# An index operation ahead of every second gather on GpSimd, in a recommendation model's kernel

## The chip, the core and the metric

The kernel runs on one core of a Trainium2 chip. A core has a matrix engine (TensorE, PE in the profile), three engines for elementwise work (VectorE or DVE, ScalarE or ACT, GpSimd or POOL) and a queue that issues plain loads and stores (SyncE, SP). Each engine works through its own list of instructions; they meet only at semaphores, which one engine raises and another waits for. Weight loads of TensorE (PEld) overlap its matmuls. The metric is the device time of one execution in microseconds.

## The reference

There are 1024 samples with 32 features each, a table of 1000 rows of 64 numbers for every feature, and three dense layers:

```python
e = emb_tables[jnp.arange(F)[None, :], x]          # 1024 x 32 x 64
gram = jnp.einsum('bid,bjd->bij', e, e)            # 32 x 32 per sample
iu, ju = jnp.triu_indices(F, k=1)
cross = gram[:, iu, ju]                            # 496 per sample
h = jnp.concatenate([e.reshape(B, F * D), cross], axis=1)
h = jax.nn.relu(h @ W1 + b1)                       # 2544 -> 1024
h = jax.nn.relu(h @ W2 + b2)                       # 1024 -> 512
logits = h @ W3 + b3                               # 512 -> 1000
return jax.nn.sigmoid(logits)
```

All is float32.

## The kernel before, in words

The samples are worked through in four blocks of 256, each as two halves of 128. A sample's 32 embeddings form 16 *tiles* of two features, 128 numbers each. A tile comes into the kernel in one of two ways. Most are **gathered**: GpSimd issues an indirect DMA (L428) that fetches, for one half of the block and one feature, 128 rows of 64 numbers into `emb`; a tile takes four gathers. The last five tiles of block 0 and the last one of the later blocks are **looked up** (`LOOKED_UP`): VectorE compares the indices with a counter (`hot`, L641) and TensorE multiplies the table with these one-hot columns (L730). So block 0 gathers 11 tiles, each later block 15: 44 gathers and then three times 60.

A gathered pair of tiles is transposed by TensorE (the step `tr`, L720), which waits for the eight gathers of the pair. ScalarE copies the result out of PSUM (`xhi`, L450, waits for `s_t`), VectorE takes the rest (`xlo`, L572), and ScalarE writes a second arrangement `z` (L458) from which TensorE makes the Gram product (the steps `gram` and `rest`, L752). Layer 1 is a sum over 16 tiles and 4 chunks of cross terms (steps `emb` and `pair`, L683 to L685): each product is split in three, so that each weight chunk must first be split by ScalarE (L446, or L444 for a table) and VectorE (L566, L563) into two parts. Layers 2 and 3 (steps `l2`, L676 to L678, and `l3`) run one block behind, beside the next block's layer 1. ScalarE takes layer 2's result out at L507 and the transposed layer 1 at L499.

One list, written out by hand in `schedule()`, sets the order of the steps; each engine walks through it and waits at semaphores. `s_used` counts the finished steps of TensorE that use a weight chunk; ScalarE waits for it before it overwrites a chunk's place, and before it reads a result that such a step leaves.

GpSimd's list is short: two index operations (iota, L407 and L408), one copy, then the 224 gathers in order of block and tile, with no other wait than for buffers. `emb` has two buffers, one for even and one for odd blocks; `released_by` names for a pair of tiles the step of TensorE after which its gathers may start. The first eight gathers of block 1 wait for nothing and follow those of block 0; the next wait for the Gram product of block 0, as those of the later blocks do for theirs.

Of the kernel before, what the change touches and what calls it, by code (L numbers as in the profile page):

```python
# [4 lines left out]
P = 128  # L5
# [136 lines left out]
def released_by(n, m):  # L142

    if n == 0 or (n, m) == (1, 0):
        return None
    if m == 0:
        return ("l2", n - 2, 3)
    done = (("gram", 0), ("emb", 0, 9), ("pair", 0, 1), ("emb", 1, 15), ("emb", 1, 1), ("l2", 0, 1), ("l2", 0, 2)) if n == 1 else \
        (("gram", n - 1), ("emb", n - 1, 11), ("emb", n - 1, 14), ("pair", n - 1, 3), ("emb", n, 1), ("l2", n - 1, 1),
         ("l2", n - 1, 2))  # L150
    return done[m - 1]


def recsys_kernel(nc, x, xt, tables, w1, w2, b2, w3, b3, ident_in, out):

    fp32, fp32r, i32 = mybir.dt.float32, mybir.dt.float32r, mybir.dt.int32
# [20 lines left out]
    def used_after(*item):  # L177

        return STEP[item] + 1
# [13 lines left out]
    with ctx:  # L193
        def sb(name, shape, dt):
            return ctx.enter_context(nc.sbuf_tensor(name, shape, dt))
# [4 lines left out]
        def sem(name):  # L200
            return ctx.enter_context(nc.semaphore(name))
# [9 lines left out]
        vals = sb("vals", [P, VC], fp32)  # L211
        xb = sb("xb", [P, 2, 2, NB], i32)
        hot = sb("hot", [P, 2, VC, NB], fp32r)
        emb = sb("emb", [P, 2, GT, BT, 2 * D], fp32)
        xhi = sb("xhi", [P, XRING, NB], fp32r)
        xlo = sb("xlo", [P, XRING, NB], fp32r)
# [25 lines left out]
        s_vals = sem("s_vals")  # L242
        s_xb = [sem(f"s_xb{i}") for i in range(2)]
        s_hot = sem("s_hot")
        s_emb = [[sem(f"s_emb{i}_{m}") for m in range((GT + 1) // 2)] for i in range(2)]
        s_raw = [sem(f"s_raw{r}") for r in range(RAWS)]
        s_whi = sem("s_whi")
# [85 lines left out]
        def _(sp):  # L333
# [15 lines left out]
            def load_x(i):  # L349
                if i >= len(LOOKED):  # L350
                    return
                _, n, k = LOOKED[i]
                if i >= 2:
                    sp.wait_ge(s_hot, VC * (i - 1))
                src = bass.AP(tensor=xt.tensor, offset=2 * k * B + n * NB, ap=[[0, P], [B, 2], [1, NB]])
                sp.dma_start(xb[:, i % 2, :, :], src).then_inc(s_xb[i % 2], 16)
# [48 lines left out]
        @block.gpsimd  # L405
        def _(pool):
            nc.gpsimd.iota(offs[:], [[0, BLOCKS * BT], [V, F]], base=0, channel_multiplier=0).then_inc(s_offs, 1)  # L407
            nc.gpsimd.iota(vali[:], [[1, VC]], base=0, channel_multiplier=VC).then_inc(s_vali, 1)  # L408
            pool.wait_ge(s_vali, 1)
            nc.gpsimd.tensor_copy(vals[:], vali[:]).then_inc(s_vals, 1)  # L410

            gathers = [(n, k, t, f) for n in range(BLOCKS) for k in range(GATHERED[n])
                       for t in range(BT) for f in range(2)]
            for g, (n, k, t, f) in enumerate(gathers):
                if (k % 2, t, f) == (0, 0, 0) and released_by(n, k // 2) is not None:
                    done = released_by(n, k // 2)
                    if done[0] == "gram":
                        pool.wait_ge(s_gram, GROUPS * (done[1] + 1))
                    else:
                        pool.wait_ge(s_used, used_after(*done))  # L420
                m = k // 2
                if g == 0:
                    pool.wait_ge(s_idx, 1)
                if (n, k, t, f) == (1, 0, 0, 0):
                    pool.wait_ge(s_idx, 2)
                if n >= 2 and (k % 2, t, f) == (0, 0, 0) and ("tr", n - 2, m) in TR:
                    pool.wait_ge(s_t, TR["tr", n - 2, m] + 1)
                nc.gpsimd.indirect_dma_start(  # L428
                    emb[:, n % 2, k, t, f * D:(f + 1) * D], None, tables,
                    bass.IndirectOffsetOnAxis(ap=idx[:, BT * n + t, 2 * k + f:2 * k + f + 1], axis=0),  # L430
                ).then_inc(s_emb[n % 2][m], 16)
# [455 lines left out]
```

## Time and profile before

| what | us |
|---|---|
| runs without a profile | 491.26, 499.67, 503.8 (median 499.67) |
| the profiled execution, its own time | 497.0 |
| its span, first to last instruction | 495.2 |
| busy: TensorE | 399.4 (81%) |
| busy: VectorE | 270.8 (55%) |
| busy: ScalarE | 247.3 (50%) |
| busy: GpSimd, 224 gathers of 1057 ns mean | 237.6 (48%) |

The span is one execution on the chip; times in rows count from its first instruction. "Idle before" is the time that an engine stood before an instruction, and behind the arrow stands what ended it: another engine's instruction, a DMA, "issue" where the profile shows nothing, or "remote" where a semaphore came from nothing that the profile can name. TensorE's granted clock is given as a share of its full 2.4 GHz.

### The profile page before, as it was taken

The page shows a single profiled execution, that of the slowest core. Times are in us where ns is not written, and L with a number is a line of the kernel's source. Part 1 is how long each engine was busy: PE and PEld are TensorE (multiplying, and loading weights), DVE is VectorE, ACT ScalarE, POOL GpSimd, SP SyncE. Part 2 cuts the span into 40 slices and gives each one's busy share as a digit, 9 for nine tenths or more (in the row PEclk, how much of TensorE's full clock was granted, in tenths as well). Part 3 has the DMA queues.
Part 4 walks back from the last instruction along what each step waited for, and adds up shares of the span by engine and source line. Part 5 has one row for each costly group of instructions (what it writes and reads, how often), then busy time and mean ns, then how long its engine had stood idle before and what let it go on. Part 6 is the DMA issues. An engine that isn't in the chain of part 4 may idle for free.

```text
span 495.2 us, 7422 instructions
## 1 busy us (share of the span) xinstructions
PE 399.4 (81%) x2864; PEld 329.4 (67%) x2864; DVE 270.8 (55%) x465; ACT 247.3 (50%) x400; POOL 237.6 (48%) x231
## 2 busy tenths in 40 slices
PE   0554027889996698969988997899988979999996
PEld 0443016668775597758866985688866967778795
DVE  5723025977673353578636543577726545756562
ACT  2420023676382454675537645763737537854652
POOL 6777760003877666506777666218765670000000
PEclk9797556998999899989998998989998998999999
DMA  7642113563984355456865653549757463658432
GB/s 242 214 131 69 27 28 109 186 195 113 283 270 149 106 172 168 149 169 197 265 196 172 209 166 103 170 128 282 263 156 228 150 179 111 207 187 276 154 101 83
DMA packets 33618, 83.68 MB, mean 169 GB/s; under 512 B 6640, under 2 KB 12976, under 8 KB 33072
## 3 DMA queue, kind: packets, MB, share of 16 engines
q1 hardware_dynamic: 26416, 75.86, 47.5%
q0 software_dynamic: 7168, 7.35, 6.8%
q8 instruction: 23, 0.38, 0.3%
q14 instruction: 11, 0.09, 0.1%
HBM read 74.90 MB, written 8.29 MB: 168 GB/s over the span
## 4 chain that ended last, share of the span: by engine, by line
PE 61%; issue 15%; ACT 8%; DVE 7%; another core or an unknown queue 5%; DMA 2%; SPq 1%; DVEq 0%; ACTq 0%
PE h1p L683 13%; PE h1p L685 12%; PE h1p L684 12%; PE misc L752 4%; ACT wsplit L446 3%; PE misc L676 3%; PE misc L678 3%; ACT z L458 3%; PE misc L677 3%; DVE wsplit L566 2%; PE misc L683 2%; PE misc L685 2%; PE misc L684 2%; PE misc L730 2%
## 5 line engine op out<-in xcount | busy, mean ns | idle before, releaser
L428 POOL DMA_INDIRECT emb<-tables_dram,idx x224 | 236.7, 1057 | 170.5 <-PE misc L752 82.9
L566 DVE TENSOR_TENSOR wsplit<-wraw,wsplit 128x512 fp32r<-128x512 f32 (+1 forms) x224 | 144.3, 687 | 85.4 <-ACT wsplit L446 52.6
L446 ACT CAST wsplit<-wraw 128x1024 fp32r<-128x1024 f32 (+1 forms) x112 | 117.0, 1048 | 53.5 <-PE h1p L685 20.8
L683 PE MATMUL h1p<-wsplit,xhi 128*128 128x512 f32 x256 | 110.9, 433 | 14.0 <-DVE xlo L578 5.0
L684 PE MATMUL h1p<-wsplit,xlo 128*128 128x512 f32 x256 | 106.9, 417 | 3.4 <-issue 3.3
L685 PE MATMUL h1p<-wsplit,xhi 128*128 128x512 f32 x256 | 106.3, 415 | 3.4 <-issue 3.4
L683 PEld LDWEIGHTS h1p<-wsplit,xhi 128*128 128x128 f32 x256 | 51.8, 202 | 29.2 <-issue 18.4
L685 PEld LDWEIGHTS h1p<-wsplit,xhi 128*128 128x128 f32 x256 | 51.5, 201 | 17.2 <-issue 4.8
L684 PEld LDWEIGHTS h1p<-wsplit,xlo 128*128 128x128 f32 x256 | 51.6, 202 | 13.9 <-issue 3.8
L458 ACT COPY z<-misc 64x256 f32<-64x256 f32 (+1 forms) x120 | 46.2, 385 | 19.1 <-DVE xlo L572 10.6
L730 PE MATMUL misc<-hot,wsplit 128*128 128x256 f32 x128 | 21.4, 312 | 41.2 <-issue 28.2
L730 PEld LDWEIGHTS misc<-hot,wsplit 128*128 128x128 f32 x128 | 19.2, 211 | 43.5 <-issue 28.9
L572 DVE TENSOR_TENSOR xlo<-misc,xhi 128x512 fp32r<-128x512 f32 (+1 forms) x30 | 19.6, 652 | 48.8 <-issue 32.6
L450 ACT CAST xhi<-misc 128x512 fp32r<-128x512 f32 (+1 forms) x30 | 16.8, 558 | 57.0 <-issue 40.1
L676 PE MATMUL misc<-h1hi,wsplit 128*128 128x256 f32 x128 | 37.1, 290 | 0.7 <-issue 0.7
L678 PE MATMUL misc<-h1hi,wsplit 128*128 128x256 f32 x128 | 36.8, 288 | 0.0
L677 PE MATMUL misc<-h1lo,wsplit 128*128 128x256 f32 x128 | 36.6, 286 | 0.0
L641 DVE TENSOR_SCALAR hot<-xb,vals 128x512 fp32r<-128x512 int32 x64 | 27.0, 484 | 3.4 <-DMA xb<-xt_dram 3.3
L752 PE MATMUL misc<-z 64*64 64x64 f32 x1024 | 20.0, 243 | 9.9 <-ACT z L458 9.9
L752 PEld LDWEIGHTS misc<-z 64*64 64x64 f32 x1024 | 18.8, 157 | 13.0 <-ACT z L458 11.6
L683 PE MATMUL misc<-wsplit,h2hi 128*128 128x500 f32 x64 | 26.0, 407 | 1.4 <-issue 1.3
L683 PE MATMUL h1p<-wsplit,gchi 128*128 128x512 f32 x64 | 25.6, 400 | 0.9 <-issue 0.9
(48 smaller groups left out, 460.3 us busy)
## 6 DMA issues: line engine op xcount, KB each, us to landing
wraw<-w_dram SPq DMA_DIRECT2D x96, 512.0 KB
wraw<-w_dram SPq DMA_DIRECT2D x16, 500.0 KB
wraw<-tables_dram SPq DMA_DIRECT2D x8, 512.0 KB
gram_scratch<-dg SPq DMA_DIRECT2D x4, 1024.0 KB
out_dram<-res SPq DMA_DIRECT2D x16, 250.0 KB
emb<-tables_dram,idx POOLq DMA_INDIRECT x224
xb<-xt_dram SPq DMA_DIRECT2D x8, 256.0 KB
gc<-gram_scratch SPq DMA_DIRECT2D x16, 64.0 KB
```

Of the source, the lines that this page charges most:

```text
L428: nc.gpsimd.indirect_dma_start(emb[:, n % 2, k, t, f * D:(f + 1) * D], None, tables, bass.IndirectOffsetOnAxis(ap=idx[:, BT * n + t, 2 * k ...
L446: nc.scalar.copy(whi(u % RING, w), wraw[:, u % RAWS, 0:w]).then_inc(s_whi, 1)
L458: last = nc.scalar.copy(z_of(n, m, odd, t), by_quad(n, m, odd, t))
L566: last = nc.vector.tensor_tensor(wlo(u % RING)[:, part], wraw[:, u % RAWS, part], whi(u % RING)[:, part].bitcast(fp32), ALU.subtract)
L676: nc.tensor.matmul(dst, whi(slot)[:, cols], hi, start=start, stop=False, skip_group_check=True)
L677: nc.tensor.matmul(dst, whi(slot)[:, cols], lo, start=False, stop=False, skip_group_check=True)
L678: return nc.tensor.matmul(dst, wlo(slot)[:, cols], hi, start=False, stop=stop, skip_group_check=True)
L683: nc.tensor.matmul(dst, hi, whi(slot)[:, cols], start=start, stop=False, skip_group_check=True)
L684: nc.tensor.matmul(dst, lo, whi(slot)[:, cols], start=False, stop=False, skip_group_check=True)
L685: return nc.tensor.matmul(dst, hi, wlo(slot)[:, cols], start=False, stop=stop, skip_group_check=True)
L730: last = nc.tensor.matmul(misc[:, i % 2, NB * f:NB * (f + 1)], wsplit[:, slot, P * (VC * f + c):P * (VC * f + c + 1)], hot[:, f, c, :], st ...
L752: last = nc.tensor.matmul(misc[D * h:D * (h + 1), 2 * (g % 2) + t, D * q:D * (q + 1)], zq, zq, start=True, stop=True)
```

## The change

Ahead of each gather of a tile's first feature, except the very first, GpSimd runs an iota that writes 256 integers in each partition to a buffer `gap` that nobody reads, and waits until it has finished. A tile half has two gathers, one for each feature, so the iota stands between every two pairs of gathers: 111 times in all, in every block. Nothing else is altered; with the new lines, the gather's line is L435 and the new iota's L426.

```diff
--- before.py
+++ after.py
@@ -211,6 +211,7 @@
         vals = sb("vals", [P, VC], fp32)
         xb = sb("xb", [P, 2, 2, NB], i32)
         hot = sb("hot", [P, 2, VC, NB], fp32r)
+        gap = sb("gap", [P, 256], i32)
         emb = sb("emb", [P, 2, GT, BT, 2 * D], fp32)
         xhi = sb("xhi", [P, XRING, NB], fp32r)
         xlo = sb("xlo", [P, XRING, NB], fp32r)
@@ -242,6 +243,7 @@
         s_vals = sem("s_vals")
         s_xb = [sem(f"s_xb{i}") for i in range(2)]
         s_hot = sem("s_hot")
+        s_gap = sem("s_gap")
         s_emb = [[sem(f"s_emb{i}_{m}") for m in range((GT + 1) // 2)] for i in range(2)]
         s_raw = [sem(f"s_raw{r}") for r in range(RAWS)]
         s_whi = sem("s_whi")
@@ -411,6 +413,7 @@
 
             gathers = [(n, k, t, f) for n in range(BLOCKS) for k in range(GATHERED[n])
                        for t in range(BT) for f in range(2)]
+            gaps = 0
             for g, (n, k, t, f) in enumerate(gathers):
                 if (k % 2, t, f) == (0, 0, 0) and released_by(n, k // 2) is not None:
                     done = released_by(n, k // 2)
@@ -418,6 +421,10 @@
                         pool.wait_ge(s_gram, GROUPS * (done[1] + 1))
                     else:
                         pool.wait_ge(s_used, used_after(*done))
+                if g > 0 and f == 0:
+                    gaps += 1
+                    nc.gpsimd.iota(gap[:], [[1, 256]], base=0, channel_multiplier=0).then_inc(s_gap, 1)
+                    pool.wait_ge(s_gap, gaps)
                 m = k // 2
                 if g == 0:
                     pool.wait_ge(s_idx, 1)
```

On GpSimd, the engine with the new instructions, the program's rows from the two old index operations on stand like this before the change (in brackets the semaphores that a row waits for):

```order
L407 IOTA offs 128x256
L408 IOTA vali 128x8
L410 CAST vals<-vali 128x8 [waits s_vali]
L428 DMA emb<-tables_dram,idx 128x64 [waits s_idx]
L428 DMA emb<-tables_dram,idx 128x64 x43
L428 DMA emb<-tables_dram,idx 128x64 [waits s_idx]
```

and like this after it:

```order
L409 IOTA offs 128x256
L410 IOTA vali 128x8
L412 CAST vals<-vali 128x8 [waits s_vali]
L435 DMA emb<-tables_dram,idx 128x64 [waits s_idx]
L435 DMA emb<-tables_dram,idx 128x64
L426 IOTA gap 128x256
L435 DMA emb<-tables_dram,idx 128x64 [waits s_gap]
```

The 44 gathers of block 0 stood in one row without a wait among them; now every second one waits for the iota just ahead of it. The lists of the other engines hold the same instructions in the same order.

## Rows read from the trace of the kernel before

**Rows 1.** The page, busy tenths of the engines in 40 equal slices.

```profile
PE   0554027889996698969988997899988979999996
...
POOL 6777760003877666506777666218765670000000
```

**Rows 2.** The page, shares of the chain that ended last.

```profile
PE 61%; issue 15%; ACT 8%; DVE 7%; another core or an unknown queue 5%; DMA 2%; SPq 1%; DVEq 0%; ACTq 0%
```

**Rows 3.** Order of time, TensorE: start, length (us), instructions, [idle before, its releaser].

```profile
20.32 1.09 PE L720 MATMUL misc<-ident,emb 128*128 128x128 f32 x4 [5.36 <-DMA emb<-tables_dram,idx]
...
30.79 0.60 PE L720 MATMUL misc<-ident,emb 128*128 128x128 f32 x4
...
71.43 1.22 PE L730 MATMUL misc<-hot,wsplit 128*128 128x256 f32 x4 [20.30 <-issue]
...
91.05 0.60 PE L720 MATMUL misc<-ident,emb 128*128 128x128 f32 x4
...
101.59 0.60 PE L720 MATMUL misc<-ident,emb 128*128 128x128 f32 x4
...
105.11 0.38 PE L720 MATMUL misc<-ident,emb 128*128 128x128 f32 x2
...
110.20 3.03 PE L752 MATMUL misc<-z 64*64 64x64 f32 x128 [1.91 <-ACT z L458]
...
295.13 0.28 PE L678 MATMUL misc<-h1hi,wsplit 128*128 128x256 f32 x1
...
313.72 0.38 PE L720 MATMUL misc<-ident,emb 128*128 128x128 f32 x2
...
322.70 3.61 PE L752 MATMUL misc<-z 64*64 64x64 f32 x128 [2.98 <-ACT z L458]
```

**Rows 4.** Order of time, ScalarE.

```profile
35.70 1.04 ACT L446 CAST wsplit<-wraw 128x1024 fp32r<-128x1024 f32 x1
69.67 0.59 ACT L450 CAST xhi<-misc 128x512 fp32r<-128x512 f32 x1 [32.93 <-issue]
...
303.52 0.84 ACT L507 ACTIVATE h2f<-misc,b2s 128x256 f32<-128x256 f32 x2 [4.71 <-remote]
```

**Rows 5.** Stretches: busy us and instructions by engine, granted clock, DMA share, GB/s.

```profile
core 0: us, PE busy (x) PEld busy (x) DVE busy (x) ACT busy (x) POOL busy (x), PEclk, DMA share, GB/s
28.00:72.20 44.20, 10.97 (x45) 8.66 (x44) 8.33 (x19) 4.54 (x9) 33.83 (x35) 0.67 0.21 55
119.20:149.00 29.80, 28.92 (x134) 23.57 (x133) 21.29 (x39) 18.16 (x27) 23.70 (x21) 1.00 0.87 264
```

**Rows 6.** Order of time, GpSimd.

```profile
0.84 0.35 POOL L407 IOTA offs<- 128x256 int32 x1 [0.40 <-POOLq L880]
1.15 0.12 POOL L408 IOTA vali<- 128x8 int32 x1
1.34 0.19 POOL L410 CAST vals<-vali 128x8 f32<-128x8 int32 x1
...
14.71 0.94 POOL L428 DMA_INDIRECT emb<-tables_dram,idx  x1 [0.30 <-issue]
...
61.12 0.94 POOL L428 DMA_INDIRECT emb<-tables_dram,idx  x1 [0.30 <-issue]
...
71.09 1.10 POOL L428 DMA_INDIRECT emb<-tables_dram,idx  x1 [0.30 <-issue]
...
224.83 0.94 POOL L428 DMA_INDIRECT emb<-tables_dram,idx  x1 [17.93 <-PE misc L752]
...
261.36 1.44 POOL L428 DMA_INDIRECT emb<-tables_dram,idx  x1 [2.43 <-remote]
...
300.65 0.94 POOL L428 DMA_INDIRECT emb<-tables_dram,idx  x1 [0.30 <-issue]
```

**Rows 7.** Waits: engine, line and whom it waited for, us in total, times, longest.

```profile
POOL emb L428 <- issue: 63.4, 208, 0.3
...
ACT h2f L507 <- remote: 25.9, 5, 7.3
```

## The prediction

> **What bounds the kernel now.** I read the busy shares by slice first. TensorE shows mostly 8 or 9 tenths from the ninth slice (99 us) on, but 0 and 2 in the fifth and sixth, where GpSimd shows 7 and 6 [rows 1]. GpSimd stays well below full, so no engine's sum is the bound; 15% of the chain that ended last is "issue", time for which the profile shows no waiting at all [rows 2]. The next view is therefore the order of time in the worst stretch.
>
> TensorE's transposes of the second gathered pair of tiles end at 31.39 us (30.79 + 0.60) [rows 3]. ScalarE's next step needs only the semaphore of those transposes (its wait is on s_t). ScalarE was idle from 36.74, yet that copy starts at 69.67: 32.93 us of idle with the result long there [rows 4]. TensorE itself stands, in the midst of its one-hot matmuls, for 20.30 us with nothing named that it waits for [rows 3]. In this stretch GpSimd did nothing but gathers, 35 of them, with the DMA engines at a share of 0.21 and TensorE's granted clock at 0.67 [rows 5]. So neither data nor DMA bandwidth was short. What was late is the word from TensorE that it had finished.
>
> The same shows later. TensorE's last layer-2 matmul before the transposes of 295.25 ends by 295.41 [rows 3]; ScalarE's copy of that layer's result starts at 303.52, after 4.71 us of idle whose releaser the profile cannot name ("remote") [rows 4]. The gathers ahead of it ended at 301.59 (300.65 + 0.94) [rows 6]. Summed, ScalarE stood 25.9 us in five such places ahead of L507 alone [rows 7]. In the last seven slices, without gathers, TensorE shows six times 9 and then the end [rows 1]. My reading, so far an inference: **while GpSimd issues gathers back to back, TensorE's signals (and in the end its own issue) are held up; a stop of GpSimd lets them through within about 2 us.** In the stretch 119.2 to 149.0 the signals came mostly on time, though gathers ran there too, with the DMA share at 0.87. There a gather took 23.70 / 21 = 1.13 us, against 33.83 / 35 = 0.97 in the bad stretch [rows 5]: VectorE was busy, GpSimd was held back now and then, and that leaves holes. In the bad stretch VectorE stands still, so GpSimd runs at full rate and the jam keeps itself alive.
>
> **What is added.** An iota of 256 columns and a wait for its own completion stand ahead of every pair of gathers but the first: 112 pairs, 111 iotas. Nothing is removed or moved, and the other engines' order is the same. The price of one pause: the iota itself 0.35 us, taken from the one of the same shape at 0.84 [rows 6]. The wake-up after its semaphore is some 0.07 us: the second iota ended by 1.27, and the cast that waits for it began at 1.34 [rows 6]. Ahead of every gather 0.3 us pass anyway ("issue", 63.4 us in 208) [rows 7], and do so still; whether the iota needs as much after a gather, or none, no row shows. So a pause costs 0.42 to 0.72 us; I take the middle, 0.57. Behind each wait are queued only gathers; who waits for those is TensorE's transposes.
>
> **First block.** The 44th gather, the last that block 0 needs, starts at 61.12 and ends at 62.06 [rows 6]. Ahead of it stand 21 pauses: 21 x 0.57 = 12.0, so 74.0. If the jam is gone, VectorE works beside the last 26 of them, and each takes 1.13 in place of 0.97 [rows 5]: 26 x 0.16 = 4.2, so 78.2. The landing: the eighth gather ended at 15.65 (14.71 + 0.94) and the transposes that wait for it began at 20.32 [rows 3, 6], 4.7 us at a busy time; the other bound is 0. I take 2, so the last transposes of the block can start at 80.2. From them to the Gram product it was 110.20 - 105.11 = 5.1 us [rows 3]; the Gram product then starts at 85.3, against 110.20: **24.9 us earlier**. TensorE's own path would allow more: two transposes stand 10.54 us apart where no gathers ran (91.05, 101.59) [rows 3]; from 30.8 on, three such steps, 3.5 to the last transposes and 5.1 to the Gram product give 71. So GpSimd becomes the limit of block 0, and signals that are still a little late, by up to 14 us in all, cost nothing there. With 0.42 a pause the gain is 28.1, with 0.72 it is 21.8.
>
> **Later blocks.** Between one block's Gram product and the last transposes of the next, 52 gathers run. In block 2 they run from 224.83 to 301.59 [rows 6], 76.8 us, of which three waits for buffers, the first of them 2.43 [rows 6], took 5.6 where 0.3 each is usual: 4.7 off, 72.1 us of gathering (71.1 and 71.3 in blocks 1 and 3, by the same count). With 26 pauses of 0.57 it is some 71.5 + 14.8 = 86.3; the waits for buffers vanish, since GpSimd now comes late to each. With 2 for landing, the last transposes of the block can start 88.3 us after the first of these gathers. Now they start 88.9 us after it (313.72 against 224.83) [rows 3, 6], and 86.8 and 88.7 in the other two. So GpSimd takes up all that the punctual signals save: 0.6 - 1.5 + 0.4 = -0.5, **about nothing**. With 0.42 a pause the three gain 11, with 0.72 they lose 12. After these transposes TensorE waits 2.98 us ahead of the Gram product for ScalarE [rows 3], itself late for the same reason (3.92 us in block 1); the next block's first gathers still run there, so I count half: **3.5**.
>
> The last block's tail holds no gather and stays. Sum: 24.9 - 0.5 + 3.5 = 27.9 us. From the profiled execution's 497.0 (span 495.2, 1.8 around it) this gives 469.1. The median of the runs is 2.7 above that execution, so **471.8; I say 471**. With the cheap pause 28.1 + 11 + 7 = 46, or 453; with the dear one 21.8 - 12 + 0 = 10, or 490. That is the likeliest case's own range.
>
> **Two rules beside the rows.** The share of the DMA engines was 0.21 where the signals were worst and 0.87 where they were mostly on time [rows 5]. The Trainium skill, "DMA: Bandwidth & Descriptors", section "Issuing engines are not separate DMA queues", has all DMAs run on the same 16 engines and interleave, whoever issues them. If that sharing were the cause, a pause of GpSimd would free nothing and the first rival's time would come; the rows speak against it. The gather's 0.97 and 1.13 us [rows 5] show VectorE's hand on GpSimd. The skill's "GPSIMD Engine Reference", section "Specifications", has GpSimd share its SBUF interfaces with VectorE; by that the iota, too, would stretch where VectorE works. Stretched like a gather, its 0.35 becomes 0.41, and 21 pauses cost 1.2 us more: inside the range.
>
> **Rivals.** *The pause is too short* (0.22). ScalarE went on some 2 us after a gather run's end (301.59 to 303.52) [rows 4, 6], and a pause gives only 0.42 to 0.72 us; if signals need a real stop, the jam lasts until the gathers end, and those end later. In block 0 all 52 gathers of the first run end with the last at 71.09 + 1.10 [rows 6], with 25 pauses 14.3 us later, and everything behind goes with it. In each later block the gather run ends 10 us later; charged half to whole, that is 15 to 30. Sum 29 to 44: 529 to 544, slower; 530 is my figure. It decides as soon as TensorE's signals wait for an empty GpSimd and not for their share. For it speaks the 20.30 us of nothing [rows 3], although GpSimd had 0.3 us between gathers all along.
>
> *Half cured* (0.18). Signals come sooner but block 0 still loses half its 33 us, with the Gram product at some 97 (a gain of 13), and the dear pause takes 12 back from the later blocks: 499, no change. Here also falls the case that the iota does not separate the gathers at all, for want of any real gap, and its cost lies under the waits for buffers.
>
> *The forecast* has the rest, 0.6: in the stretch 119.2 to 149.0 TensorE was busy 28.92 of 29.80 us with gathers slowed by a sixth [rows 5], and the pauses slow them by more.
>
> **Chances and range.** Runs of this kernel tell a change of about 2% (10 us) from none. Of the forecast's range (453 to 490) all but the top end is faster by over 2%; faster 0.6, within 2% 0.17, slower 0.23. The range of 8 in 10 takes in the half-cured case and the nearest part of the slower one, 452 to 512, and leaves out most of the first rival.
>
> **What the new profile would show.** If I am right: ScalarE's wait of 32.93 us gone; TensorE's busy share no longer 0 and 2 tenths in the fifth and sixth slice; the Gram product of block 0 at 80 to 90 us; GpSimd with hardly an idle microsecond between the Gram products but its pauses, a pair of gathers each 2.9 to 3.4 us; transposes of the last tiles of each later block waiting for gathers. If the first rival is right: the long waits of ScalarE still end some 2 us after GpSimd's stops, and these come later. My prediction fails outright if a pause costs above 1 us, since 26 of them then outgrow the slack of every later block.

## The result and the profile after

The changed kernel takes **445.59 us** (median of 10 runs, 444.48 to 449.13), the kernel before, run beside it, 494.43 (10 runs, 487.11 to 503.8): a ratio of **0.908 [0.903, 0.912]**. A ratio with an interval compares the runs near the fastest of each kernel, a median takes in all of them. The forecast was 471, its own range 453 to 490, the wide one 452 to 512: the direction was right, but the time lies below both ranges, and the gain (48.8 us by the medians) was nearly twice the 27.9 forecast. The profiled execution took 445.65, with a span of 443.8; from 495.2 that is 51.4 us less.

The page of the changed kernel: the busy shares by slice, and the chain that ended last.

```profile
PE   0595877799999958899999988899999988999996
...
POOL 6888888458788878458878878368788782000000
...
POOL 45%; PE 36%; issue 14%; DMA 3%; ACT 1%; POOLq 0%; DVE 0%
```

Against [rows 1] TensorE's 0 and 2 in the fifth and sixth slices are gone; from the second slice on it shows 5 or more. The chain that was 61% TensorE [rows 2] is now 45% GpSimd.

TensorE in order of time (start, length, instructions, idle before and its releaser): the second pair's transposes, the last ones of block 0, the first half of its Gram product in pieces (its beginning), the last transposes of block 2, and the second half of block 2's Gram product.

```profile
30.27 0.66 PE L727 MATMUL misc<-ident,emb 128*128 128x128 f32 x4
...
73.81 0.38 PE L727 MATMUL misc<-ident,emb 128*128 128x128 f32 x2
...
77.07 1.16 PE L759 MATMUL misc<-z 64*64 64x64 f32 x47
78.61 0.75 PE L759 MATMUL misc<-z 64*64 64x64 f32 x34 [0.38 <-issue]
79.61 0.35 PE L759 MATMUL misc<-z 64*64 64x64 f32 x5 [0.24 <-issue]
80.33 0.35 PE L759 MATMUL misc<-z 64*64 64x64 f32 x4 [0.37 <-issue]
...
271.90 0.44 PE L727 MATMUL misc<-ident,emb 128*128 128x128 f32 x2 [1.79 <-DMA emb<-tables_dram,idx]
...
288.18 2.10 PE L759 MATMUL misc<-z 64*64 64x64 f32 x128
```

ScalarE's copy of the transposes of 30.27, and one of its copies of a layer-2 result:

```profile
30.97 0.59 ACT L457 CAST xhi<-misc 128x512 fp32r<-128x512 f32 x1 [1.40 <-PE misc L727]
...
255.86 0.84 ACT L514 ACTIVATE h2f<-misc,b2s 128x256 f32<-128x256 f32 x2 [1.65 <-PE misc L685]
```

The copy ahead of which ScalarE stood idle for 32.93 us [rows 4] now starts at 30.97, 0.04 us after the transposes end (30.27 + 0.66), and the profile names TensorE as its releaser. Block 0's Gram product starts at 77.07 against 110.20 [rows 3].

The two stretches of [rows 5] again (busy us and instructions by engine, granted clock, DMA share, GB/s):

```profile
28.00:72.20 44.20, 32.32 (x152) 25.78 (x151) 34.58 (x70) 22.04 (x40) 35.70 (x45) 0.92 0.58 175
119.20:149.00 29.80, 29.80 (x179) 26.16 (x178) 18.43 (x30) 19.42 (x33) 24.24 (x30) 1.00 0.70 208
```

In the first, TensorE now works 32.32 us where it worked 10.97. GpSimd, in order of time: a pause and its neighbours, and the last gather of block 0.

```profile
4.82 0.94 POOL L435 DMA_INDIRECT emb<-tables_dram,idx  x1 [0.30 <-issue]
5.78 0.35 POOL L426 IOTA gap<- 128x256 int32 x1
6.41 0.99 POOL L435 DMA_INDIRECT emb<-tables_dram,idx  x1 [0.27 <-POOL gap L426]
7.70 1.18 POOL L435 DMA_INDIRECT emb<-tables_dram,idx  x1 [0.30 <-issue]
...
70.56 0.94 POOL L435 DMA_INDIRECT emb<-tables_dram,idx  x1 [0.30 <-issue]
```

The waits of the changed kernel (engine, line and whom it waited for, us in total, times, longest):

```profile
POOL emb L435 <- issue: 44.7, 151, 0.3
...
PE misc L727 <- DMA emb<-tables_dram,idx: 29.1, 10, 5.3
...
POOL gap L426 <- PE misc L759: 24.1, 3, 8.3
...
POOL emb L435 <- POOL gap L426: 19.4, 71, 0.4
ACT h2f L514 <- PE misc L685: 11.7, 7, 1.8
...
PE misc L759 <- issue: 6.7, 20, 0.4
```

Three readings. ScalarE's 25.9 us of waits with an unnamed releaser ahead of its layer-2 copies [rows 7] have become 11.7 us with TensorE named, none over 1.8. TensorE's transposes now wait 29.1 us for gathered rows: GpSimd is the limit that they wait for. And the price of a pause can be read: the iota begins 0.02 us after a gather's end (4.82 + 0.94 = 5.76), the next gather 0.28 us after the iota's end. So the hole is 0.65 us, while a gather without a pause still follows after 0.30. **One pause costs 0.35 us**: over 108 such holes the mean is 0.651 against 0.305 at 112 plain ones, 0.346 more.

For the experiments I sum the **late signals**: for each of ScalarE's waits on TensorE whose signal came last, the time from the end of the TensorE instruction that completes the count, or of ScalarE's own instruction before if that ended later, to the start of the ScalarE instruction, if over 0.3 us. Before, they make 123.4 us, 27 of them over 1 us; after, 14.2 us and 7. Each such sum is from one profiled execution; two more of the changed kernel gave 22.2 and 27.6. Split by blocks, each up to the end of its Gram product, the sums are 45.0, 27.9, 26.5 and 21.5 us before, and 2.0, 4.7, 3.8 and 2.0 after.

The delay lies ahead of the semaphore and not in ScalarE's waking, where the trace has the semaphore's record too: the count that the matmul ending at 295.41 completes [rows 3] is recorded at 303.49, 0.03 us before ScalarE's copy at 303.52 [rows 4]. In the changed kernel the same step's matmul in block 2 ends at 255.78, and the count is recorded at 255.84.

### The profile page after: what moved, and what is told of

It reads as the page before. It is cut to its first block, busy times and chain, and to the rows that moved or that the text cites. A ratio compares the mean times of both kernels' runs of the same rounds, so it can differ in the third digit from the quotient of the medians.

```text
span 443.8 us, 7534 instructions
## 1 busy us (share of the span) xinstructions
PE 390.2 (88%) x2864; PEld 324.8 (73%) x2864; DVE 274.6 (62%) x465; ACT 247.3 (56%) x400; POOL 277.3 (62%) x342
## 4 chain that ended last, share of the span: by engine, by line
POOL 45%; PE 36%; issue 14%; DMA 3%; ACT 1%; POOLq 0%; DVE 0%
POOL emb L435 38%; PE h1p L690 7%; POOL gap L426 7%; PE h1p L691 7%; PE h1p L692 7%; PE misc L759 4%; DMA emb<-tables_dram,idx 2%; PE misc L692 2%; PE misc L690 2%; PE misc L691 2%; PE misc L683 2%; PE misc L685 2%; PE misc L684 2%; PE misc L727 1%; PE misc L715 1%
## 5 line engine op out<-in xcount | busy, mean ns | idle before, releaser
L435 POOL DMA_INDIRECT emb<-tables_dram,idx x224 | 235.5, 1051 | 66.3 <-issue 44.7
L690 PE MATMUL h1p<-wsplit,xhi 128*128 128x512 f32 x256 | 108.4, 423 | 0.0
L691 PE MATMUL h1p<-wsplit,xlo 128*128 128x512 f32 x256 | 105.0, 410 | 0.0
L692 PE MATMUL h1p<-wsplit,xhi 128*128 128x512 f32 x256 | 104.7, 409 | 0.0
L692 PEld LDWEIGHTS h1p<-wsplit,xhi 128*128 128x128 f32 x256 | 50.6, 198 | 12.5
L690 PEld LDWEIGHTS h1p<-wsplit,xhi 128*128 128x128 f32 x256 | 50.8, 198 | 11.0
L426 POOL IOTA gap<- 128x256 int32 x111 | 41.0, 370 | 25.2 <-PE misc L759 24.1
L727 PE MATMUL misc<-ident,emb 128*128 128x128 f32 x112 | 19.1, 294 | 29.1 <-DMA emb<-tables_dram,idx 29.1
L579 DVE TENSOR_TENSOR xlo<-misc,xhi 128x512 fp32r<-128x512 f32 (+1 forms) x30 | 19.6, 654 | 31.3 <-ACT xhi L457 21.5
L727 PEld LDWEIGHTS misc<-ident,emb 128*128 128x128 f32 x112 | 13.7, 149 | 34.4 <-DMA emb<-tables_dram,idx 28.2
L480 ACT COPY dg<-misc 32x512 f32<-32x512 f32 x32 | 18.4, 576 | 34.8 <-PE misc L759 30.4
L597 DVE COPY dg<-misc 32x512 f32<-32x512 f32 x32 | 22.2, 693 | 25.0 <-PE misc L759 20.4
L648 DVE TENSOR_SCALAR hot<-xb,vals 128x512 fp32r<-128x512 int32 x64 | 30.4, 537 | 3.1 <-DMA xb<-xt_dram 3.0
L759 PE MATMUL misc<-z 64*64 64x64 f32 x1024 | 23.5, 225 | 6.9 <-issue 6.7
```

What stands on the lines that cost most here:

```text
L426: nc.gpsimd.iota(gap[:], [[1, 256]], base=0, channel_multiplier=0).then_inc(s_gap, 1)
L435: nc.gpsimd.indirect_dma_start(emb[:, n % 2, k, t, f * D:(f + 1) * D], None, tables, bass.IndirectOffsetOnAxis(ap=idx[:, BT * n + t, 2 * k ...
L690: nc.tensor.matmul(dst, hi, whi(slot)[:, cols], start=start, stop=False, skip_group_check=True)
L691: nc.tensor.matmul(dst, lo, whi(slot)[:, cols], start=False, stop=False, skip_group_check=True)
L692: return nc.tensor.matmul(dst, hi, wlo(slot)[:, cols], start=False, stop=stop, skip_group_check=True)
L759: last = nc.tensor.matmul(misc[D * h:D * (h + 1), 2 * (g % 2) + t, D * q:D * (q + 1)], zq, zq, start=True, stop=True)
```

## Experiments: stop or hole, and which block

Theory A is the prediction's: back-to-back gathers hold TensorE's signals up, and a longer hole between gathers lets them through. Theory B is its first rival in another form: it is GpSimd standing at a wait that lets them through, not the hole. The first four kernels shared a chip and runs of the kernel before (median 502.17, 500.02 to 511.59).

**A short iota.** The wait stays, the iota shrinks to 8 columns.

```diff
-nc.gpsimd.iota(gap[:], [[1, 256]], ...)
+nc.gpsimd.iota(gap[:, 0:8], [[1, 8]], ...)
```

> The iota writes 8 columns, not 256, with its own wait kept. An iota of that width took 0.12 us before the gathers, so a break between two gathers is 0.02 + 0.12 + 0.27 = 0.41 us, against 0.31 without a pause and 0.64 with the iota of 256. Theory A (TensorE's signals pass in the holes that GpSimd leaves, so the hole's length counts): a third of the added hole is left, the long waits of ScalarE come back in good part, 470 to 490 us. Theory B (what counts is that GpSimd's queue stops at a wait at all, however short): the jam stays gone and the gathers run 0.23 us a pause faster, 26 pauses a block, so the chain through the gathers is 5 us shorter in each block and the time is 425 to 436 us.

Measured: 482.59 us, ratio 0.953 [0.943, 0.963]; the holes are 0.43 us, the late signals 98.9 us, 26 over 1 us. ScalarE's largest wait and GpSimd's iotas (busy us, mean ns):

```profile
ACT xhi L457 <- remote: 32.9, 8, 11.7
```

```profile
L426 POOL IOTA gap<- 128x8 int32 x111 | 17.9, 161 | 65.9 <-PE misc L759 46.9 <-PE h1p L692 13.3 <-remote 4.6
```

The same 111 stops bring half the gain: a stop alone is not it.

**No stop.** The iota of 256 columns stays, in one of two buffers, but GpSimd waits only for the iota of two pauses before, which has long ended (2.2 us of gathers' waits for iotas remain, in 13 places, against 19.4 us in 71).

```diff
+if gaps > 2:
+    pool.wait_ge(s_gap, gaps - 2)
-nc.gpsimd.iota(gap[:], [[1, 256]], ...)
+nc.gpsimd.iota(gap[:, gaps % 2, :], [[1, 256]], ...)
-pool.wait_ge(s_gap, gaps)
```

> The iota of 256 columns stays, but GpSimd waits only for the one of two pauses earlier, which has long ended: its queue never stops. Two buffers are written in turn. Theory A (the hole counts): the break between two gathers stays about 0.02 + 0.36 + 0.30 = 0.68 us, the time about 446 to 452 us. Theory B (the stop at the wait counts): the jam is back and the gathers are no faster, 490 to 515 us.

Measured: 456.09 us, ratio 0.908 [0.902, 0.915], as the change. The holes are 0.54 us, since the 0.27 us after the iota overlap. Block 0 is cured (its Gram product starts at 76.75), but some signals of the later blocks are late:

```profile
ACT xhi L458 <- remote: 30.4, 9, 5.7
```

The late signals sum to 73.3 us (2.8 of them in block 0); the pause is 0.24 us here and not 0.35, which may pay for them. **B falls**: hardly a stop is left and the gain stands.

**One part alone.** Pauses in block 0 only (21 iotas), and in the later blocks only (90).

```diff
-if g > 0 and f == 0:
+if g > 0 and f == 0 and n == 0:
```

> Pauses only among the 44 gathers of block 0. If the gain of each block is its own: block 0 gave 33.1 us up to its Gram product and lost 6.6 in it, so 494.4 - 26.5 = 468 us. If the jam of the later blocks hangs on what block 0 leaves behind, more of it goes too: 445 to 455 us.

```diff
-if g > 0 and f == 0:
+if g > 0 and f == 0 and n > 0:
```

> Pauses only in the later three blocks. If the gain of each block is its own: the later blocks gave 24.4 us by the traces, so 494.4 - 24.4 = 470 us; the first eight gathers of block 1, which follow those of block 0, have pauses here and may shorten block 0's jam by a few us. If the jam of block 0 sets all, the time stays at 490 to 497 us.

Measured: block 0 alone 478.02 us, 0.953 [0.945, 0.961]; the later blocks alone 477.06, 0.950 [0.944, 0.955]. The first kernel shows cause and effect side by side: block 0, with pauses, has no signal over 0.3 us late, and the blocks without have 34.1, 26.2 and 28.8 us of late signals, no less than before. It has half of the change's gain, so with block 0's pauses in place those of the later blocks bring the other half, where the prediction had 3 us. The product of the two ratios is 0.905, near the 0.908 of the whole change, but that is in part chance, as the second kernel gained its time elsewhere. Part came in block 0: the first gathers for block 1 run there, and with pauses among them the jam breaks at 68 us:

```profile
68.07 0.58 ACT L457 CAST xhi<-misc 128x512 fp32r<-128x512 f32 x1 [17.76 <-remote]
```

17.76 us in place of 32.93 [rows 4]; the second half of block 0's Gram product ended 10.7 us earlier than before. Block 1's last transposes came 6.7 us sooner after the Gram product; in blocks 2 and 3 they came 90.5 and 90.0 us after it, against 89.2 and 89.0 before, and the late signals there are 23.9 and 22.1 us, as before (26.5 and 21.5). So pauses of the full length did not clear these two blocks, as they did in the changed kernel. Why stays open; the change itself was not run on this chip.

## Experiments: the price of a pause, and the Gram product

The next four ran on another chip (before: median 494.93, 490.38 to 499.76). The changed kernel comes first, as a control.

> The changed kernel itself, as a yardstick on this chip. The second experiment's chip ran the kernel before at 502 us and showed late signals in later blocks even with full pauses there. If those hang on the chip, this one shows some of them too where the kernel before is slow; the ratio stays 0.90 to 0.915.

Measured: 444.52 us, 0.900 [0.892, 0.909].

**A pause ahead of every gather**: 223 iotas.

```diff
-if g > 0 and f == 0:
+if g > 0:
```

> A pause ahead of every gather, 223 in all. Theory A (holes let the signals pass, and GpSimd is then the bound): signals on time everywhere, and the 99 pauses added on the path (21 in block 0, 26 in each later block) cost 0.35 us each, 34 us: ratio to the kernel before 0.97 to 0.98. Theory C (the jam is only half gone with the change, and longer holes pay): faster than the change, ratio below 0.90.

Measured: 480.32 us, 0.972 [0.963, 0.981], 35.8 us slower than the change. 112 more pauses of 0.346 are 38.8 us on GpSimd: nearly all of it shows, so by the end GpSimd is the bound. The late signals (14.7 us) do not fall further, and TensorE's transposes wait twice as long for rows as in the change (29.1 us there):

```profile
PE misc L727 <- DMA emb<-tables_dram,idx: 58.6, 15, 9.1
```

So the pause per pair had cured what pauses of this length can cure, and each further one costs its price.

**Holes at the Gram product.** The pieces of the Gram product at 77.07, 3 to 47 matmuls each with 0.23 to 0.40 us of "issue" between, stand beside gathers; its second half, and all of block 3, beside none. The first halves of the four blocks take 8.38, 5.65, 5.83 and, in block 3, 2.10 us. The next kernel has an iota of 512 columns ahead of each of the first eight gathers of a later block, which run there; the one after it lets them wait until that product is done.

```diff
-if g > 0 and f == 0:
+if g > 0 and (f == 0 or (n > 0 and k < 2)):
     gaps += 1
-    nc.gpsimd.iota(gap[:], [[1, 256]], ...)
+    cols = 512 if n > 0 and k < 2 else 256
+    nc.gpsimd.iota(gap[:, 0:cols], [[1, cols]], ...)
```

> The change, and beside it a longer iota (512 columns) ahead of each of the eight first gathers of a later block, which run beside the Gram product of the block before. These have 22 us to spare and GpSimd stood 8 us idle after them. Theory A: in the changed kernel the Gram product's first half takes 5.7 to 8.4 us beside gathers and 2.1 alone, so with more holes it takes 3 to 4: 9 to 12 us gained, ratio 0.88 to 0.89. Rival: the Gram product is long there for another reason (its copies), nothing gained, 0.905 to 0.915.

```diff
-    if n == 0 or (n, m) == (1, 0):
+    if n == 0:
         return None
     if m == 0:
-        return ("l2", n - 2, 3)
+        return ("gram", n - 1)
```

> The change, but the eight first gathers of a later block wait until the Gram product of the block before is done, so that none runs beside it. Theory A: the Gram product's first half falls to 2.1 to 3.0 us and its late signals are gone; the path through the gathers grows by eight gathers and four pauses, 11.5 us a block, of which the Gram product gives back 3 to 6: slower than the change by 15 to 28 us, ratio 0.935 to 0.965. Rival (gathers beside it don't matter): the first half stays at 5.7 us or more.

Measured: with the long holes **435.6 us, 0.881 [0.873, 0.890]**, 8.9 us better than the change and the best of all kernels here; with the gathers kept away 460.55, 0.933 [0.924, 0.942]. Block 0's Gram product with the long holes:

```profile
76.98 2.39 PE L760 MATMUL misc<-z 64*64 64x64 f32 x103
79.77 0.62 PE L760 MATMUL misc<-z 64*64 64x64 f32 x25 [0.39 <-issue]
```

and with no gathers beside it, both halves, and then the waits for rows:

```profile
75.57 2.10 PE L759 MATMUL misc<-z 64*64 64x64 f32 x128
...
80.60 2.10 PE L759 MATMUL misc<-z 64*64 64x64 f32 x128
```

```profile
PE misc L727 <- DMA emb<-tables_dram,idx: 50.7, 15, 5.8
```

The first half takes 3.41 (76.98 to 80.39), 4.22 and 3.21 us with long holes, 2.10 in every block without gathers. So gathers beside it do slow the Gram product. But keeping them away leaves GpSimd idle (41.8 us in three waits for the Gram product, against 24.1) and the rows come later: that costs more than the product gains.

## Experiments: how long and how many holes

Third set: the chip of the first four (before: median 500.58, 489.71 to 503.32). With runs so far apart I give ratios of medians without an interval, and behind each the ratio of the lowest times. The edits change the condition to `g % 4 == 0` (every fourth gather), the iota to 128 columns, or both the condition and the columns.

> The iota of 256 columns and its wait stand ahead of every fourth gather: 55 holes of 0.64 us in place of 111, all else as in the change. If one hole of this size clears what has piled up, however many gathers stand between two holes, TensorE's signals stay punctual, and 56 pauses of 0.346 us = 19 us less lie on GpSimd; with the waits that show up behind them some 12 us remain, so about 0.88 of the time before. If what counts is how much of GpSimd's time is free of gathers (it falls from 0.64 us in 2.7 to 0.64 in 4.9), the late signals come back as in the run with the short iota: 0.94 to 0.96.

> The iota ahead of every pair has 128 columns, so a hole of some 0.53 us, between the 0.43 of the short iota (ratio 0.953) and the 0.64 of the change (0.908). If the length of a hole works by degrees, 0.92 to 0.94 with some 50 us of late signals. If there is a length from which holes suffice, either 0.90 (the same relief, 12 us of pauses less) or 0.95.

> The long holes beside the Gram product as in the run with holes there (0.881), but elsewhere one hole per four gathers. If sparse holes suffice away from the Gram product, 15 us of pauses go and the time is about 0.855 of that before; if they do not, the late signals come back there and the time is 0.92 or above, and the gain beside the Gram product cannot be had together with fewer pauses.

> One hole per four gathers, but with an iota of 512 columns, so 0.86 us in place of 0.64, and nearly the same share of GpSimd's time as the change's holes (0.86 in 5.1 us against 0.64 in 2.7 is still less). If the length of the single hole decides, this is better than one short hole per four, by the late signals, and no worse than the change: 0.89 to 0.91. If the number of holes decides, it equals the kernel with the shorter hole per four gathers plus 55 x 0.21 us = 12 us at most.

Measured: a hole per four gathers 473.17 us (0.945; 0.955), with late signals of 127.0 us, no fewer than before. The same with the longer iota 455.89 (0.911; 0.924), late signals 56.0. Half the iota per pair 459.84 (0.919; 0.923), 70.5. Long holes at the Gram product and one per four elsewhere 457.31 (0.914; 0.932), 90.4. ScalarE's wait for the transposes with one hole per four, then with one long hole per four:

```profile
ACT xhi L457 <- remote: 42.8, 10, 9.3
```

```profile
ACT xhi L457 <- remote: 25.0, 6, 8.5
```

Sparse short holes do not do; number and length of the holes both count. The hope that fewer pauses might be had for free falls. The kernel with the Gram product's long holes and sparse ones elsewhere came out on either side of the 0.92 expected, with the late signals that were to mean failure. The first kernel also shows a limit of the measure: at 127.0 us of late signals, more than the 123.4 before, it is still 5% faster, since the sum counts waits whether or not the end of the program hangs on them. (The profiled executions of the kernel with one short hole per four and of the half iota took 480.02 and 462.47 us.)

That chip had not run the change itself, and iotas differ from mere stops in that they write. The last four kernels take both up side by side, with few runs each (before: median 485.08, 475.21 to 498.19): the change, the half iota, and in place of the iota two or three iotas of 8 columns, each with its wait.

```diff
-nc.gpsimd.iota(gap[:], [[1, 256]], ...)
+nc.gpsimd.iota(gap[:, 0:8], [[1, 8]], ...)
 pool.wait_ge(s_gap, gaps)
+gaps += 1
+nc.gpsimd.iota(gap[:, 0:8], [[1, 8]], ...)
+pool.wait_ge(s_gap, gaps)
```

> The change itself, on the chip of the three kernels that run beside it. If chips differ little, 0.90 to 0.915 of the time before, holes of 0.64 us and some 14 to 22 us of late signals.

> Again 128 columns, beside the change on one chip. If the relief grows with the length of the hole, it is 0.01 to 0.02 of the ratio slower than the change, with 50 to 70 us of late signals, although its pauses cost 12 us less. If the earlier difference was the chip's, it is as fast as the change or faster.

> Ahead of every pair two iotas of 8 columns, each with its wait: hardly any data is written, and the hole is some 0.6 us, made of waits. If it is the time in which GpSimd issues no gather that counts, the late signals fall to those of the hole of 0.53 us or below, 20 to 60 us, and the ratio is 0.90 to 0.92. If the long write of the iota does something of its own (it holds back the gather's successor or its data path), tiny iotas do no more than the one tiny iota did: 0.95 and 90 us or more.

> Three tiny iotas with their waits ahead of every pair, a hole of some 0.8 us. By time alone the signals are as punctual as in the change or better, late ones 10 to 20 us, and since GpSimd then bounds the blocks, 112 x 0.16 = 18 us of longer holes cost 10 to 18 us against the change: 0.92 to 0.94. By the iota's writing it stays at 0.95 with late signals of 90 us.

| ahead of a pair | hole, us (median) | late signals, us | time, us (runs) |
|---|---|---|---|
| iota of 256 columns | 0.64 | 27.6 | 446.35 (442.9 to 447.89) |
| iota of 128 columns | 0.53 | 64.2 | 444.82 (444.74 to 451.17) |
| two iotas of 8 columns | 0.63 | 18.6 | 459.21 (455.1 to 460.02) |
| three iotas of 8 columns | 0.84 | 17.2 | 477.85 (474.78 to 479.48) |

In this set the signals follow the time that is free of gathers, whatever fills it: the two tiny iotas write a sixteenth of the columns and clear as much as the long one. The expectation that half the iota would be slower missed: its late signals came, and its cheaper pauses (111 x 0.11 = 12 us) can have paid for them. The tiny iotas cost more than expected: three of them 31 us against 10 to 18. With two of them the mean hole is 0.697 against 0.653 (5 us in 111) and a gather 1092 ns against 1040 (12 us in 224; in the changed kernel's own profile it was 1051).

```profile
L438 POOL DMA_INDIRECT emb<-tables_dram,idx x224 | 244.5, 1092 | 70.7 <-issue 45.7 <-POOL gap L429 23.1 <-DVE idx L563 1.9
L426 POOL IOTA gap<- 128x8 int32 x111 | 17.8, 161 | 24.3 <-PE misc L762 23.2
L429 POOL IOTA gap<- 128x8 int32 x111 | 16.5, 149 | 7.6
```

Why the gathers lengthen there was not tried.

Last, half iotas away from the Gram product with the long holes at it, beside the kernel with full ones (before: median 500.73, 497.88 to 506.85).

```diff
-cols = 512 if n > 0 and k < 2 else 256
+cols = 512 if n > 0 and k < 2 else 128
```

> The kernel with long holes beside the Gram product once more, as a control: 0.87 to 0.89 of the time before, late signals 10 to 20 us.

> Long holes beside the Gram product, half iotas (128 columns) elsewhere. If the two trade as they did without the long holes (64 us of late signals paid for by 11 us of cheaper pauses), it is within 1% of the kernel with full iotas, 0.87 to 0.89. If the later blocks, now earlier at their Gram products, have no slack left for late signals, it is 2% slower, about 0.90. Faster than 0.865 would say that the half iota suffices.

Measured: full iotas 440.18 us, 0.878 [0.871, 0.885], late signals 48.2 us in its profiled execution of 445.06, against the 10 to 20 expected and the 10.7 of the earlier one, of 435.24; half iotas 444.81, 0.886 [0.879, 0.893], 69.6 us. The difference lies in whole blocks: blocks 2 and 3 have 21.5 and 19.6 us of late signals where the same kernel had 3.1 and 2.0. The sum thus differs by tens of us between executions of one kernel, and the order of the kernels by it is rougher than the order by time. The medians stand 1.1% apart with overlapping intervals: the cheaper pauses again pay for about what they lose. The kernel with long holes at the Gram product and full iotas elsewhere stays the best.

## Why the prediction was right, and wrong in size

**The bound and the mechanism: right, but for one clause.** ScalarE's 32.93 us are gone, the fifth and sixth slice show 8 and 7, GpSimd bounds block 0, and the last transposes of each later block wait for gathers. The first rival fell (no wait grew into the end of the gathers), and so did the half-cured case. Of the signs named, block 0's Gram product came at 77.07, ahead of the 80 to 90.

The clause that does not hold is that a stop of GpSimd lets the signals through. In the trace that it was read from, the copy at 69.67 began between two gathers as close as all the others:

```profile
68.60 0.94 POOL L428 DMA_INDIRECT emb<-tables_dram,idx  x1 [0.30 <-issue]
69.85 0.94 POOL L428 DMA_INDIRECT emb<-tables_dram,idx  x1 [0.30 <-issue]
```

So a jam can also end while the gathers go on, and the 2 us after the last gather at 301.59 are one case.

The Trainium skill, "DMA: Bandwidth & Descriptors", section "Issuing engines are not separate DMA queues", has all DMAs run on the same 16 engines. No run here tests that rule by itself; that sharing them held the signals up is not borne out, as their share in the stretch 28.0 to 72.2 rose from 0.21 to 0.58 while the signals became punctual. The Trainium skill, "GPSIMD Engine Reference", section "Specifications", has GpSimd share its SBUF interfaces with VectorE. The trace agrees: the 78 iotas that ran beside VectorE for over half of their time took 0.374 us in the mean and up to 0.590, the other 33 took 0.358 and at most 0.368.

**The step that failed: the price of a pause.** "So a pause costs 0.42 to 0.72 us; I take the middle, 0.57." It costs 0.346, below the low end, and 99 of them stood in the sum (21 and three times 26): 99 x 0.224 = 22 us of the 23.5 us by which 27.9 fell short of 51.4. The row that I had did not decide what the 0.3 us "issue" ahead of a gather are. I let the iota's wake-up and its own start stand beside them. They fall inside: the iota starts at once, and the gather needs its usual 0.27 us once more after it. With 0.346 in the prediction's own formula the forecast is 471.8 - 22.2 = 449.6, 4 us from the result. That it comes so near is in part luck: block 0 up to its Gram product and the later blocks' gathers would still be 3.5 and 7.6 us short, and what was lost at the Gram products and the ends takes 9.9 us back. The sum also started from 499.67, the median of three runs, where ten gave 494.43.

Term by term, from the two traces, in us gained:

| term | predicted | measured |
|---|---|---|
| block 0, to the start of its Gram product | 24.9 | 33.1 |
| block 0, Gram product to the end of its second half | 0 | -6.6 |
| blocks 1 to 3, first gather after the Gram product to last transposes | -0.5 | 24.6 |
| blocks 1 to 3, last transposes to the end of the Gram product | 3.5 | 0.7 |
| start of the gathers after a Gram product, last tail | 0 | -0.5 |
| sum | 27.9 | 51.3 |

**Block 0.** Its last gather ends at 71.50 (70.56 + 0.94), not at 78.2: the pauses are 4.7 us of the difference, and the rest is that the last 26 gathers lengthened from 0.97 to 1.06 us and not to 1.13. From that end to the transposes it was 2.3 us, near the 2 assumed, and from them to the Gram product 3.3 and not 5.1.

**Later blocks.** The 52 gathers took 78.5, 78.5 and 78.4 us, not 86.3: 5.8 of the 7.8 are the price of the pause, 2.0 mostly that the gathers were shorter than before (1.05 against 1.07 to 1.09). "About nothing" became 6.8, 9.0 and 8.9 us, and the kernel with block 0's pauses alone, at half the gain, bears out that the rest comes from the later blocks once block 0 has its own.

**What I had not seen.** Once block 0 is early, its Gram product meets the first gathers for block 1 and takes 8.38 us where it took 3.03 [rows 3], with no gather beside it and a granted clock of 0.64: 6.6 us lost with what follows. The same meeting ate the 3.5 us that I had given the later blocks. The kernel with long holes there got 8.9 us back, the one without gathers there showed the clean 2.10.

What stays open is the path by which gathers hold TensorE's signals up. The runs show the dependence on pauses between gathers; they show no resource of which both make use. Every pause both frees GpSimd and thins out the gathers, and no run separates the two. For the second speaks the stretch 119.2 to 149.0, where the signals were mostly on time at the usual 0.3 us between gathers, each 1.13 us long [rows 5]. In the bad stretch the DMA share was 0.21 [rows 5], which speaks against the transfers themselves. Late loading of code was not what held block 0 up: the queue that the profile calls instruction moved a packet at 43.4 us and its next at 71.9, when ScalarE's copy (69.67) and TensorE's matmuls (71.43) had already begun.

## What to carry to other kernels

An engine that stands idle with its input long finished ("issue", "remote" in the waits) beside a GpSimd that issues gathers without a break is worth a try: put a short GpSimd operation ahead of every second gather, and size it by the waits that vanish against the 0.35 us that each one costs. Price an added instruction by the hole that it makes, read from one run; here that was the usual gap and the iota's own length (0.305 + 0.35 us), with nothing on top for its wake-up or its start, and 0.54 us where nothing waited for it. And when a stall is cured, look up what the freed work will meet: here short matmuls beside gathers lost 6.6 us of the gain.

## What the runs showed of the hardware that I had not expected

The late signals fell from 123.4 us with gathers 0.305 us apart to 14 to 28 us with 0.64 us at every second gather; between them stand 99 us at 0.43 and 64 to 73 at 0.53. The fall goes by blocks. At 0.53 or 0.54 block 0 has 0.5 to 3.3 us in all three kernels, where it had 45.0; of their nine later blocks one has 3.8 and the others 18 to 28, as before. As far as these few executions go, a longer hole makes a late block rarer and not each block a little better. It is no guarantee either: with holes of 0.64 two blocks stayed late in the kernel with pauses in the later blocks only, two in one of two executions of the kernel with long holes at the Gram product, and one (15.1 us) in one of three of the changed kernel. Whether one long iota or two tiny ones filled 0.63 us made little difference (27.6 and 18.6 us).

128 small matmuls that take 2.10 us alone took up to 8.38 us beside gathers in the changed kernel, in bursts of 3 to 47, from 79.61 on about 0.7 us apart. Its 128x512 matmuls of layer 1, most of them beside gathers too, show no idle time before them in the page's groups (0.0 us in 768).
